# The last stage of a mixture-of-experts layer: weighting gathered rows with diagonal matrices, and another way to half of the deviations

**Trace summary.** How to read it: one execution, slowest core, us unless ns; L and a number is a source line. 1 busy time by engine, 2 the same in 40 slices (tenths; PEclk the granted TensorE clock), 3 DMA queues, 4 the chain that set the end, 5 groups by cost and what they waited for, 6 DMA issues and landing times.

```text
span 484.2 us, 11938 instructions
## 1 busy us (share of the span) xinstructions
PE 424.4 (88%) x3708; PEld 400.3 (83%) x3708; DVE 340.2 (70%) x1066; ACT 288.5 (60%) x712; POOL 271.1 (56%) x384
## 2 busy tenths in 40 slices
PE   8799999999999999997788899989999999998000
PEld 8798999999999999987777799978999999997000
DVE  2836374847567574869786588789888888874990
ACT  2736372736345372734555588976778888885451
POOL 6103131625354452644756168768778888885771
PEclk9999999999999999999999899999999999999555
DMA  8803415251432523269995445322323333303921
GB/s 324 288 3 109 152 34 196 78 185 68 144 154 75 211 77 133 89 210 368 341 329 207 111 124 137 91 62 72 94 69 93 93 93 96 93 3 91 329 68 33
DMA packets 36954, 66.90 MB, mean 138 GB/s; under 512 B 5836, under 2 KB 24074, under 8 KB 36654
## 3 DMA queue, kind: packets, MB, share of 16 engines
q1 hardware_dynamic: 29502, 47.06, 31.5%
q0 software_dynamic: 5280, 11.12, 6.6%
q10 hardware_dynamic: 2112, 7.96, 4.1%
HBM read 45.42 MB, written 23.77 MB: 143 GB/s over the span
## 4 chain that ended last, share of the span: by engine, by line
PE 53%; POOL 14%; issue 12%; DVE 9%; DMA 5%; ACT 4%; SPq 1%; POOLq 0%; ACTq 0%; DVEq 0%
PE p_qkv L1377 9%; POOL routed L643 7%; PE p_o L1415 6%; PE p_qkv L1385 6%; PE p_qkv L1541 6%; PE p_o L1563 5%; PE p_row L1327 5%; PE p_o L1408 5%; POOL ve L633 2%; PE p_scb L1548 2%; PE p_scb L1394 2%; PE p_lg L1430 2%; DMA wbuf<-in_w_qkv 1%; PE p_row L1497 1%; PE p_qkv L1366 1%
## 5 line engine op out<-in xcount | busy, mean ns | idle before, releaser
L643 POOL DMA_INDIRECT routed<-ysb,didx x62 | 77.3, 1247 | 14.8 <-issue 13.2
L1563 PE MATMUL p_o<-W,gT 128*128 (+1 forms) x420 | 80.6, 329 | 0.0
L1541 PE MATMUL p_qkv<-W,XH 128*128 (+1 forms) x234 | 73.2, 367 | 1.5 <-DVE XL L1132 0.7
L828 ACT ACTIVATE gT<-p_scb,lnc 128x128 f32<-128x128 f32 x186 | 71.4, 460 | 1.0 <-PE p_scb L1548 1.0
L1563 PEld LDWEIGHTS p_o<-W,gT 128*128 128x128 f32 x420 | 67.6, 192 | 0.0
L628 POOL DMA_INDIRECT slots<-acc,idx x48 | 50.1, 1044 | 18.9 <-issue 11.6
L812 ACT ACTIVATE g<-p_qkv 128x384 f32<-128x384 f32 x78 | 38.3, 491 | 34.2 <-PE p_qkv L1541 34.0
L1541 PE MATMUL p_qkv<-W,XL 128*128 (+3 forms) x156 | 53.1, 341 | 0.0
L1145 DVE TENSOR_SCALAR g<-g,mv,rs 128x384 f32<-128x384 f32 x78 | 39.8, 510 | 15.4 <-POOL rs L636 14.3
L1377 PE MATMUL p_qkv<-h0hi,wqkv 128*128 128x256 f32 x240 | 49.5, 287 | 0.9 <-ACT kT L764 0.8
L636 POOL TENSOR_TENSOR rs<-ve,consts 128x1 f32<-128x1 f32 x78 | 44.7, 573 | 6.5
(11 more groups left out here) (194 smaller groups left out, 1007.1 us busy)
## 6 DMA issues: line engine op xcount, KB each, us to landing
xg<-slots SPq DMA_DIRECT2D x62, 130.0 KB, 2.1
kept<-W ACTq DMA_DIRECT2D x13, 576.0 KB, 5.3
W<-kept SPq DMA_DIRECT2D x13, 576.0 KB, 11.4
xin<-in_patches SPq DMA_DIRECT2D x16, 384.0 KB, 5.1
w1raw<-in_fc_w SPq DMA_DIRECT2D x16, 384.0 KB, 3.1
W<-in_fc_w SPq DMA_DIRECT2D x16, 288.0 KB, 12.1
ycomb<-routed SPq DMA_DIRECT2D x16, 288.0 KB, 6.1
slots<-in_spare SPq DMA_DIRECT2D x15, 130.0 KB, 2.6
```

What stands on the lines that cost most here:

```text
L643: pool.indirect_dma_start(Y, bass.IndirectOffsetOnAxis(ap=didx[i % NDI][:, 0:1], axis=0), ysb[i % NY][:, :], None, bounds_check=TRASH - 1, ...
L828: last = act.activation(gT[n % 2][:, cols], p_g[:, cols], ACT.Identity, bias=b, scale=w)
L1541: mm = pe.matmul(p_h[h_bank(n)], x, m, start=(k == 0), stop=(k == len(terms) - 1))
L1563: mm = pe.matmul(y, gT[n % 2][:, f * P:(f + 1) * P], c[:, f, :], start=(f == 0 and not last_shared), stop=(f == FC - 1))
```

**Old kernel.**

| what | us |
|---|---|
| time, median of 3 runs (lowest, highest) | 485.95 (484.76, 487.11) |
| the profiled execution's own time | 486.01 |
| its span | 484.2 |
| TensorE busy | 424.4 |
| VectorE busy | 340.2 |
| ScalarE busy | 288.5 |
| GpSimd busy | 271.1 |

**Computes.**

```python
topv, topi = jax.lax.top_k(probs, K_ROUTE)          # K_ROUTE = 3
combine = combine.at[jnp.arange(T)[:, None], topi].add(topv)
combine = combine.at[:, :K_SHARED].add(1.0)
...
y = jnp.einsum('eth,ehd->etd', h, fc2_w) + fc2_b[:, None, :]
out = jnp.einsum('te,etd->td', combine, y)
...
h = _layernorm(h + ffn, axis=-1)                    # (x - m) / sqrt(v + 1e-5)
```

**Patch.** The weighted sum of a tile goes to TensorE: the identity times `acc`, and two diagonal matrices of weights times the first two gathered rows, in one accumulation in a PSUM bank (eight banks in turn). ScalarE makes the first set of diagonals, GpSimd the second. VectorE adds the third row by one multiply-add that reads the bank, and takes pairs of tiles through statistics together. Tiles 0 to 7 keep GpSimd's power; for tiles 8 to 15, in two groups of four, ScalarE takes a square root, and VectorE a reciprocal and one Newton step. The last two tiles are normalised by VectorE. Some semaphores of the router's table are merged.

```diff
         after = over(w1_at + 3 * 4 * F * 4, w2_at)
         ycomb = after("ycomb", [P, NT, ROUTE, D])
+        diag = after("diag", [P, ROUTE - 1, NT, P])
...
             for j in range(NT):
-                sp.wait_ge(s_fin, j + 1)
+                if j < NT - 2:
+                    sp.wait_ge(s_fin, j + 1)
+                else:
+                    sp.wait_ge(s_last, j - NT + 3)
                 sp.dma_start(out[j * P:(j + 1) * P, :], acc[:, j, 0:D]).then_inc(s_out, 16)
...
-            def add_third(j):
-
-                pool.wait_ge(s_scaled, j + 1)
+            def weigh_second(j):
+
                 if j == 0:
-                    pool.wait_ge(s_initd, HEAD // 2)
-                    pool.wait_ge(s_ya, NT)
-                pool.tensor_tensor(acc[:, j, 0:D], ycomb[:, j, 2, :], acc[:, j, 0:D], ALU.add).then_inc(s_third, 1)
+                    pool.wait_ge(s_h, HEAD + NR)
+                pool.tensor_scalar(diag[:, 1, j, :], ident, wk[:, j, 1:2], None, ALU.mult).then_inc(s_diag[1], 1)
...
             for j in range(NT):
-                add_third(j)
-                if j % 2 and j > 2:
-                    final_deviation(j // 2 - 1)
-            final_deviation(NT // 2 - 1)
+                weigh_second(j)
+            for m in range(POWERS):
+                final_deviation(m)
...
-            for j in range(NT + 4):
-                if j < NT:
-                    act.wait_ge(s_yl[load_of(j)], 16 if j < 2 else 32)
-                    act.activation(ycomb[:, j, 2, :], ycomb[:, j, 2, :], ACT.Identity, scale=wk[:, j, 2:3]) \
-                        .then_inc(s_scaled, 1)
-                if j >= 4:
-                    act.wait_ge(s_fp, 3 * ((j - 4) // 2 + 1))
-                    act.activation(acc[:, j - 4, 0:D], acc[:, j - 4, 0:D], ACT.Identity, bias=shift2[:, j - 4:j - 3],
-                                   scale=rs2[:, j - 4:j - 3]).then_inc(s_fin, 1)
+            act.wait_ge(s_h, HEAD + NR)
+            for j in range(NT):
+                act.activation(diag[:, 0, j, :], ident, ACT.Copy, scale=wk[:, j, 0:1]).then_inc(s_diag[0], 1)
+            act.activation(sd2[:, 0:1], eps[:, :], ACT.Sqrt)
+            for j in range(NT - 2):
+                if j == 7:
+                    act.wait_ge(s_f, 4 * (POWERS + 2))
+                    act.activation(sd2[:, QUADS[0]], mv2[:, QUADS[0], 1], ACT.Sqrt, bias=eps[:, :]).then_inc(s_sd, 1)
+                if j == 11:
+                    act.wait_ge(s_f, 4 * (POWERS + 4))
+                    act.activation(sd2[:, QUADS[1]], mv2[:, QUADS[1], 1], ACT.Sqrt, bias=eps[:, :]).then_inc(s_sd, 1)
+                if j < 2 * POWERS:
+                    act.wait_ge(s_fp, 3 * (j // 2 + 1))
+                else:
+                    act.wait_ge(s_inv, 6 * ((j - 2 * POWERS) // 4 + 1))
+                act.activation(acc[:, j, 0:D], acc[:, j, 0:D], ACT.Identity, bias=shift2[:, j:j + 1],
+                               scale=rs2[:, j:j + 1]).then_inc(s_fin, 1)
...
             def combine(j):
-                dve.wait_ge(s_third, j + 1)
-                for k in range(ROUTE - 1):
-                    dve.scalar_tensor_tensor(out=acc[:, j, 0:D], in0=ycomb[:, j, k, :], scalar=wk[:, j, k:k + 1],
-                                             in1=acc[:, j, 0:D], op0=ALU.mult, op1=ALU.add).then_inc(s_f, 1)
-                    dve.wait_ge(s_f, 4 * j + k + 1)
-                dve.bn_stats(st2[:, j, :], acc[:, j, 0:D]).then_inc(s_f, 1)
-                dve.wait_ge(s_f, 4 * j + 3)
-                dve.bn_aggr(mv2[:, j, :], st2[:, j, :]).then_inc(s_f, 1)
-
+
+                dve.wait_ge(s_z, j + 1)
+                if j == 0:
+                    dve.wait_ge(s_initd, HEAD // 2)
+                dve.scalar_tensor_tensor(out=acc[:, j, 0:D], in0=ycomb[:, j, 2, :], scalar=wk[:, j, 2:3],
+                                         in1=p_z[j % 8], op0=ALU.mult, op1=ALU.add).then_inc(s_f, 1)
+
+            def measure(j):
+
+                dve.wait_ge(s_f, 4 * (j // 2) + j % 2 + 1)
+                dve.bn_stats(st2[:, j, :], acc[:, j, 0:D]).then_inc(s_fs, 1)
+
+            def finish(m):
+
+                two = slice(2 * m, 2 * m + 2)
+                for j in (2 * m, 2 * m + 1):
+                    dve.wait_ge(s_fs, j + 1)
+                    dve.bn_aggr(mv2[:, j, :], st2[:, j, :]).then_inc(s_f, 1)
+
+            def invert(q):
+
+                four = QUADS[q]
+                dve.wait_ge(s_sd, q + 1)
+                dve.reciprocal(rs2[:, four], sd2[:, four]).then_inc(s_inv, 1)
...
+                dve.scalar_tensor_tensor(out=shift2[:, four], in0=mv2[:, four, 0], scalar=-1.0, in1=rs2[:, four],
+                                         op0=ALU.mult, op1=ALU.mult).then_inc(s_inv, 1)
...
-            for j in range(NT):
-                combine(j)
+            for m in range(NT // 2):
+                combine(2 * m)
+                combine(2 * m + 1)
+                if m == POWERS + 2:
+                    invert(0)
+                measure(2 * m)
+                measure(2 * m + 1)
+                finish(m)
+            invert(1)
+            dve.tensor_scalar(acc[:, NT - 2, 0:D], acc[:, NT - 2, 0:D], mv2[:, NT - 2, 0:1], rs2[:, NT - 2:NT - 1],
+                              ALU.subtract, ALU.mult).then_inc(s_last, 1)
+            dve.tensor_scalar(acc[:, NT - 1, 0:D], acc[:, NT - 1, 0:D], mv2[:, NT - 1, 0:1], rs2[:, NT - 1:NT],
+                              ALU.subtract, ALU.mult).then_inc(s_last, 1)
...
+            def settled(j):
+
+                if j == 0:
+                    pe.wait_ge(s_xl, NS)
+                    pe.wait_ge(s_initd, HEAD // 2)
+                    pe.wait_ge(s_ya, HEAD)
+                if j == 3:
+                    pe.wait_ge(s_gc, NS)
+                    evacuated(pe, NS - 1)
+                if j >= 8:
+                    pe.wait_ge(s_f, 4 * ((j - 8) // 2) + j % 2 + 1)
+                pe.matmul(p_z[j % 8], ident, acc[:, j, 0:D], start=True, stop=False)
+
+            def gathered(j):
+
+                pe.wait_ge(s_yl[load_of(j)], 16 if j < 2 else 32)
+                for k in range(ROUTE - 1):
+                    pe.wait_ge(s_diag[k], j + 1)
+                    mm = pe.matmul(p_z[j % 8], diag[:, k, j, :], ycomb[:, j, k, :], start=False, stop=(k == ROUTE - 2))
+                mm.then_inc(s_z, 1)
...
+            for j in range(8):
+                settled(j)
+            for j in range(NT):
+                gathered(j)
+                if 1 <= j < 9:
+                    settled(j + 7)
```

More of the change, by code:

```diff
@@ L56 @@
 NX, NY, NGB, NDI = 4, 3, 3, 9
+POWERS = 4
+QUADS = [slice(2 * POWERS + 4 * q, 2 * POWERS + 4 * q + 4) for q in range((NT - 2 * POWERS) // 4)]
 PREPS = [0] + list(range(3, E)) + [2, 1]
@@ L273, in vit_layer @@
         ncol = sb("ncol", [ER, 1])
+        eps = sb("eps", [P, 1])
         ge = sb("ge", [ER, 16])
@@ L299, in vit_layer @@
         mv2 = taken("mv2", [P, NT, 2])
+        sd2 = taken("sd2", [P, NT])
         ve2 = taken("ve2", [P, NT])
+        less2 = taken("less2", [P, NT])
         rs2 = taken("rs2", [P, NT])
-        less2 = taken("less2", [P, NT])
         shift2 = taken("shift2", [P, NT])
@@ L333, in vit_layer @@
         p_k = p_lg
+        p_z = [b[:, 0:D] for b in (p_row, p_rk, p_lg, p_qkv[0], p_scb, p_qkv[1], p_o, p_o[:, 512:1024])]
         p_proj = [p_o[:, 0:D]] * (NT - 2) + [p_qkv[1][:, 0:D], p_o[:, 0:D]]
@@ L404, in vit_layer @@
         s_va = sem("s_va")
-        s_padded = sem("s_padded")
         s_lncp = sem("s_lncp")
@@ L418, in vit_layer @@
         s_xsc = [sem(f"s_xsc{n}") for n in range(NB)]
[L419 to L425, removed]
+        s_tally = sem("s_tally")
+        s_columns = sem("s_columns")
         s_fillrow = sem("s_fillrow")
@@ L454, in vit_layer @@
         s_yl = [sem(f"s_yl{q}") for q in range(NT // 2 + 1)]
-        s_third = sem("s_third")
-        s_scaled = sem("s_scaled")
+        s_diag = [sem(f"s_diag{k}") for k in range(ROUTE - 1)]
+        s_z = sem("s_z")
         s_f = sem("s_f")
+        s_fs = sem("s_fs")
         s_fp = sem("s_fp")
+        s_last = sem("s_last")
+        s_sd = sem("s_sd")
+        s_inv = sem("s_inv")
         s_fin = sem("s_fin")
@@ L651, in step @@
                     deviation(it + 1)
-            def add_third(j):
-                pool.wait_ge(s_scaled, j + 1)
+            def weigh_second(j):
                 if j == 0:
-                    pool.wait_ge(s_initd, HEAD // 2)
-                    pool.wait_ge(s_ya, NT)
-                pool.tensor_tensor(acc[:, j, 0:D], ycomb[:, j, 2, :], acc[:, j, 0:D], ALU.add).then_inc(s_third, 1)
+                    pool.wait_ge(s_h, HEAD + NR)
+                pool.tensor_scalar(diag[:, 1, j, :], ident, wk[:, j, 1:2], None, ALU.mult).then_inc(s_diag[1], 1)
             def final_deviation(m):
                 two = slice(2 * m, 2 * m + 2)
-                pool.wait_ge(s_f, 8 * (m + 1))
+                pool.wait_ge(s_f, 4 * (m + 1))
                 pool.tensor_scalar(less2[:, two], mv2[:, two, 0], -1.0, None, ALU.mult)
```

(43 more changed lines are left out.)

**Estimate beforehand.** VectorE was taken to bound the last stage from tile 8: 459.0 + 8 x 0.92 + 0.8 gives 467.2, plus a 2.5 to 3 us tail, last store about 470 against 475.9. About 6 us less: 480.0 us, range 477.6 to 482.6.

**Outcome.** Change in run time: -2.8%.

The changed kernel takes 472.2 us (median of 4 runs, 471.04 to 472.52) against 486.11 for the kernel before beside it: ratio 0.9716, 95% interval 0.9691 to 0.974; the medians lie 13.9 us apart. The predicted range began at 477.6. The profiled execution took 472.35 us; its span is 470.5 us, 13.7 less than the 484.2 of before.

A forecast was written before the change was run, and what follows sets the result against it.

The forecast's parts named there:

- the last store is ready at about 470, against 475.9 ... Sum: about 6 us less: End of the last stage: last store ready at about 470 us instead of 475.9, so about 6 us less in total.
- The pace of the last stage: Last stage: TensorE product 0.38 us, tile 15 ready at 464.7; VectorE sets the pace from tile 8, 0.92 us each.
- the tail from the last statistics to the last store: After the first Newton group at 467.2 us: square root, six small steps and last tiles, estimated at 2.5 to 3 us.
- The start of the stage: Last stage, as gathered rows begin to land: first load put at 449.46 us, with eight identity products able to run before.
- That the diagonals are made while the loads run: Before the products of the last stage: diagonals and table are made during the loads; no time was given for them.
- The half clock as the way to the other side: TensorE at half clock all last stage: 40 products take 30.4 us, not 15.2, ending about 494; slower overall had chance 0.05.

**Why the prediction was wrong: it counted the last store, and not what came behind it.**

The direction was right, the size was not: forecast was 480.0 us with a range from 477.6, measured were 472.2.

**The main cause of the outcome.** The change pays twice. The last stage is faster, so that the stores land 7.5 us sooner (470.1 us against 477.6 in the profiled executions). And GpSimd leaves the stage early. Its closing drain (the DRAIN instruction at the end of its program) takes 9.3 us from the start of its last instruction, and the program waits for it. Before, it ran to 483.9 us, 6.3 us behind the stores; after the change it ends at 468.5, ahead of them, and the wait behind the stores shrinks by 6.2 us. Three runs show it. With one tiny GpSimd instruction put at the end of the changed kernel, the stores landed no later and the gain shrank from 2.8% to 2.0%. With GpSimd's power kept for all pairs in the changed kernel, the stores landed 1.2 us sooner, counted from the loads, but the drain ended 6.5 us behind them, and the kernel took 477.96 us (ratio 0.9849). With GpSimd taken out of the last four tiles of the old kernel, and no diagonal products, the stores landed 1.4 us later and the kernel was still 0.8% faster.

**The step that failed: "the last store is ready at about 470, against 475.9 ... Sum: about 6 us less".** This carried the 8.3 us between the last normalising instruction (475.88) and the end of the span (484.2) over as a fixed tail. But the stores had landed after 1.7 of them, and the rest was GpSimd's drain, which did not hang on the stores. This term was missing, and it is worth 6.2 us of the 13.7. Of the 7.8 us by which the forecast missed the time, it makes 6.2; the pace of the stage makes the other 1.6. The old kernel's trace had it: the row from which 475.88 was read is of ScalarE's own closing drain (its last instruction ends there too), and GpSimd's drain, 9.3 us from 474.6, stands in the view of the block's last line, and SyncE's 6.4 us of waiting in the view of waits.

**The pace of the last stage: right in kind, too slow in size.** The last store was forecast ready at about 470; it was issued at 468.4. A product was taken as 0.38 us, a third of 1.14 us for three; that duration runs over the start of the next group, and the chain of waits gives 0.97 us for three. In the new stage a product took 0.33, and tile 15's sum was ready at 462.4 us, not 464.7. VectorE was taken at 0.92 us a tile; with pairs interleaved it was 1.37 / 2 = 0.69, and the last statistics were done at 464.9, not 467.2. The other way round, the first Newton group took 1.1 us, not 0.8, and the tail from the last statistics to the last store was forecast at 2.5 to 3 us and took 468.4 - 464.9 = 3.5.

**The start of the stage: right by chance.** It was put at 449.46 us, as the landing of the first load. That row is of the fourth load. In the old kernel ScalarE's first instruction on a gathered row began at 446 us, when the first load landed:

```profile
445.99 0.45 ACT L944 ACTIVATE ycomb<-ycomb,wk 128x192 f32<-128x192 f32 x1 [1.05 <-DMA ycomb<-routed]
```

In the new kernel the products with gathered rows began at 449.3 us all the same, but not because of the loads: TensorE was at its last step until 446.7, and the eight identity products, which stand ahead in its program, took 2.6 us.

**That the diagonals are made while the loads run: nearly right.** GpSimd made its 16 at one every 0.58 us, to 452.1 us, ScalarE one every 0.29, to 449.7; the loads landed up to 460.3. GpSimd's first deviations began at 452.2, though their statistics were ready at 451.8; this 0.4 us is not in the chain.

**The half clock as the way to the other side: it did not come.** TensorE was busy all the time from 444 to 462 us, at a granted clock of 1.00 throughout. Ahead of the stage, the identity products closed the gap in which the clock had fallen before.

**What the view of waits names.** Before, SyncE's 6.4 us are put down to TensorE's queue; TensorE was idle at half clock (0.50) through the old stage. With products on TensorE in that stage that nobody reads, so that its clock was 1.00 from 458 us on and it worked until the stores had landed, the kernel took 485.2 us, ratio 1.0017 (0.9996 to 1.0037), and the 6.4 us stayed. Why the view names TensorE is not shown; the end of the drain, at 483.9 us, just before the last semaphores, tells who was late.

Why the drain takes 9.3 us was not tried. It was 9.3 to 9.4 us in all six traces, and ended 9.1 us after the end of GpSimd's last instruction, whether that came at 459 or at 475 us. All six kernels issue 110 indirect transfers from GpSimd, so that nothing here tells whether these cause it.

**What to carry to other kernels.**

Find what ends the program, not only what ends the work: look at each engine's closing drain beside the landing of the last store. Here GpSimd's last instruction had to start some 9.4 us before the end of the stores; what it did later cost as much as if it stood in the chain, even an instruction of 0.2 us. Where small work must be done late, as the deviations here, give it to another engine, even at a loss of about a microsecond in the stage itself. And take the rate of a product from the chain, or from the starts of several, not from the span of a group that overlaps the next.

**What the runs showed of the hardware.**

In these traces a closing drain is recorded while its engine still works, and all but GpSimd's end with that work. In the old kernel ScalarE's runs from 474.9 us for 1.0 us, and its last instruction ends at 475.88; VectorE's lasts 0.22 us and TensorE's 1.6, and both end within 0.1 us of the engine's last instruction. GpSimd's 9.3 us run on for 9.1 us after its last instruction (474.86 to 483.94), and so in all six traces. SyncE's took 7 ns.

At the program's start four engines' drains took 7 to 10 ns and GpSimd's 0.17 us. The Trainium skill, "VectorE: DVE Perf Modes", section "The DRAIN you can't avoid", gives about 12 ns, on all five engines, for drains of the runtime's preamble and postamble. The drains here carry lines of the program, so they need not be of that kind; the four at the start and SyncE's at the end are as short, GpSimd's are not at either end.

In the stage GpSimd's 128 x 128 multiplications by a column followed each other every 0.58 us (0.61 us each by the record) and ScalarE's every 0.29 (0.40). GpSimd's four small steps on 128 x 2 numbers, 1.65 us a pair where it was not waiting, were slower than VectorE's whole work on two tiles, 1.37 us.
